# Gathered rows two heads at a time, with running sums in one PSUM bank that attention gives up

## The chip, the cores and the metric

The kernel runs on one core of one Trainium2 chip. A core has five engines with their own instruction queues: PE (TensorE, matrix products), DVE (VectorE), ACT (ScalarE), POOL (GpSimd) and SP (which here only starts plain transfers). They share SBUF (128 partitions) and PSUM (8 banks of 128 x 512 fp32, here `ps[0]` to `ps[7]`), and signal each other through semaphores. The metric is the time of one execution on the device in microseconds (us), lower is better.

## The reference, cut to what matters

Four layers of a graph network, each with a mixing step and a feed-forward step, run over 64 graphs of 128 nodes with 128 features. The change touches only the feed-forward step of the third layer, a product-key memory with causal attention over what it looks up: every node picks 16 rows for each of 8 heads out of tables of 8 x 16,384 rows, sums them with weights, and the sums serve as keys and values.

```
def _L2_ffn_ref(x, Wq_pk, pk_keys, Wq, keys_table, values_table, Wo):
    q = (x @ Wq).reshape(b, n, HEADS, DIM) * DIM ** (-0.5)
    kv_scores, indices = _pk(x, Wq_pk, pk_keys)
    ind = indices + offsets[None, None, :, None]
    k = jnp.einsum('bnhk,bnhkd->bnhd', kv_scores, keys_table[ind])
    v = jnp.einsum('bnhk,bnhkd->bnhd', kv_scores, values_table[ind])
    sim = jnp.einsum('bihd,bjhd->bhij', q, k)
    sim = jnp.where(causal, sim, neg)
    attn = jax.nn.softmax(sim, axis=-1)
    out = jnp.einsum('bhij,bjhd->bhid', attn, v)
    return out.transpose(0, 2, 1, 3).reshape(b, n, HEADS * DIM) @ Wo
```

## The kernel before

The 64 graphs go through in 16 groups of 4 graphs (a graph is one "tile" of 128 nodes). `one_pass` is a software pipeline over the groups: in pass i the first six steps (up to the search for indices) run for group i, the gather and the attention for group i-1, and the last layer for group i-2. 16 of the 18 passes gather, all but the first and the last; the passes in the middle are a hardware loop. A pass ends with a barrier of all engines.

In a gathering pass POOL runs `gather_pool` and nothing else: 512 indirect DMAs (L1123), one after the other. Each reads one column of 128 indices out of `idx_cur` and fetches 128 table rows of 1 KB (128 key and 128 value elements, side by side) into one of 24 slots of `ring` in SBUF. There are 128 of them for each of 4 tiles (8 heads x 16 rows). Gather n waits until the sum of gather n-24 is done (`sums_done`), since it reuses that slot.

DVE adds each row to its head's running sum (`sum_dve`, n is the same number): L1141 multiplies the first row of a head (k = 0) by its weight column and writes `kv`; L1144 does `kv = ring * weight + kv` for the other 15 (`scalar_tensor_tensor`, 128 x 256 fp32). `kv` lies in SBUF and holds two tiles. The order before is k outside and the 8 heads inside, so a sum depends on the one 8 places earlier. DVE also does the vector work of all other stages. The place of the sums among that work is written out by hand: `fill(n)` in the code of a stage moves the sums on by a fixed pace, and `sums((t + 1) * PER_TILE)` finishes tile t before its attention. This order does not depend on how fast anything is.

Attention of a tile (`attend_pe`, `attend_act`, `attend_dve`) runs in two halves of 4 heads, with three banks named for each half in `at_bank`: the first for queries and later for transposed weights, the second for keys and later for the output, the third for scores. `ps[7]` was the scores bank of the first half, and held the projection `y` at the end; nothing else in the kernel uses it.

Of the kernel before, what the change touches and what calls it, by code (L numbers as in the profile page):

```python
# [23 lines left out]
ALU = mybir.AluOpType  # L24
# [3 lines left out]
P = 128  # L28
# [6 lines left out]
HEADS = 8  # L35
TOPK = 16
# [3 lines left out]
RING = 24  # L40
PER_TILE = HEADS * TOPK
# [55 lines left out]
def build(nc, x_d, adj_d, table_d, wbig_d, cols_d, rows_d, b2_d, out_d):  # L97
# [3 lines left out]
    with ExitStack() as ctx:  # L101
# [28 lines left out]
        def W(name, a=0, n=None):  # L130
            o, size = woff[name]
            return wbig[:, o + a:o + (size if n is None else a + n)]
# [22 lines left out]
        ring = sb("ring", [P, RING, 2 * P])  # L155
        kv = sb("kv", [P, 2, HEADS, 2 * P])
# [40 lines left out]
        ps = [ctx.enter_context(nc.psum_tensor(f"ps{k}", [P, 512], F32))[:] for k in range(8)]  # L197
# [149 lines left out]
        def mm(out, lhsT, rhs, start, stop):  # L347
            return nc.tensor.matmul(out, lhsT, rhs, start=start, stop=stop, skip_group_check=True)  # L348
# [5 lines left out]
        def chunk(ap, k, n=P):  # L354
            return ap[:, k * n:(k + 1) * n]
# [756 lines left out]

        def gather_pool(pool):
            for n in range(GRAPHS * PER_TILE):
                t, k, h = n // PER_TILE, n % PER_TILE // HEADS, n % HEADS
                if n % PER_TILE == 0 and t >= 2:
                    pool.wait_ge(LATE[2].sem, LATE[2].at(("idx", t)))
                if n >= RING:  # L1120
                    pool.wait_ge(sums_done, n - RING + 1)
                c = t * PER_TILE + h * TOPK + k
                pool.indirect_dma_start(ring[:, n % RING, :], None, table_d,  # L1123
                                        bass.IndirectOffsetOnAxis(idx_cur[:, c:c + 1], 0))\
                    .then_inc(ring_full[n % RING], 16)

            pool.wait_ge(sums_done, GRAPHS * PER_TILE)
            pool.dma_reset(range(ring_full[0].num, ring_full[-1].num + 1))

        def sum_dve(dve, n, old):  # L1130

            t, k, h = n // PER_TILE, n % PER_TILE // HEADS, n % HEADS
            c = t * PER_TILE + h * TOPK + k
            w = wgt_cur[:, c:c + 1]
            acc = kv[:, t % 2, h, :]
            dve.wait_ge(ring_full[n % RING], 16 * (n // RING + 1))
            if k == 0:
                reader = t - 2 + old
                if reader >= 0 and t >= 1:
                    dve.wait_ge(AT[0].sem, AT[0].at("o1", reader))  # L1140
                nc.vector.tensor_scalar(acc, ring[:, n % RING, :], w, None, ALU.mult).then_inc(sums_done, 1)  # L1141
            else:
                dve.wait_ge(sums_done, n - HEADS + 1)
                nc.vector.scalar_tensor_tensor(acc, ring[:, n % RING, :], w, acc, ALU.mult, ALU.add)\  # L1144
                    .then_inc(sums_done, 1)

        at_buf = [(at_q, at_k, at_s), (tmp[0], tmp[1], tmp[2])]
        at_bank = [(5, 6, 7), (1, 2, 3)]  # L1150

        def attend_pe(pe, turn, t, xq, before):

            Pe, A, D = AT
            if turn >= 1:
                pe.wait_ge(D.sem, D.at("x", turn - 1))
            for steps_before, last in before:
                pe.wait_ge(steps_before.sem, steps_before.at(last))
            for f in range(2):
                q, k, _ = at_bank[f]  # L1160
                for j in range(4):
                    ins = mm(chunk(ps[q], j), chunk(W("wq"), 4 * f + j), xq, True, True)
                ins.then_inc(Pe.sem, 1)
            if t is not None:
                pe.wait_ge(sums_done, (t + 1) * PER_TILE)
            slot = GRAPHS - 1 if t is None else t
            for f in range(2):
                for j in range(4):
                    ins = nc.tensor.transpose(chunk(ps[at_bank[f][1]], j), kv[:, slot % 2, 4 * f + j, 0:P], ident)
                ins.then_inc(Pe.sem, 1)  # L1170
            for f in range(2):
                q, k, _ = at_buf[f]
                pe.wait_ge(A.sem, A.at(f"k{f}", turn))
                for j in range(4):
                    ins = mm(chunk(ps[at_bank[f][2]], j), chunk(q, j), chunk(k, j), True, True)
                ins.then_inc(Pe.sem, 1)
            for f in range(2):
                pe.wait_ge(D.sem, D.at(f"p{f}", turn))
                for j in range(4):
                    ins = nc.tensor.transpose(chunk(ps[at_bank[f][0]], j), chunk(at_buf[f][2], j), ident)  # L1180
                ins.then_inc(Pe.sem, 1)
            for f in range(2):
                pe.wait_ge(A.sem, A.at(f"pT{f}", turn))
                for j in range(4):
                    ins = mm(chunk(ps[at_bank[f][1]], j), kv[:, slot % 2, 4 * f + j, P:2 * P], chunk(at_buf[f][0], j),
                             True, True)
                ins.then_inc(Pe.sem, 1)
            for f in range(2):
                pe.wait_ge(A.sem, A.at(f"o{f}", turn))
                for j in range(4):  # L1190
                    h = 4 * f + j
                    ins = mm(ps[7][:, 0:P], chunk(at_buf[f][1], j), chunk(W("wo"), h), h == 0, h == HEADS - 1)
            ins.then_inc(Pe.sem, 1)

        def attend_act(act, turn):
# [22 lines left out]
        def attend_dve(dve, ch, turn, x, fill):  # L1218
            Pe, A, D = AT
            fill(10)  # L1220
            for f in range(2):
                w, hs = at_buf[f][2], slice(4 * f, 4 * f + 4)
                dve.wait_ge(Pe.sem, Pe.at(f"s{f}", turn))
                ch.link(nc.vector.tensor_tensor(v4(w), v4(ps[at_bank[f][2]]),
                                                causal.unsqueeze(1).to_broadcast([P, 4, P]), ALU.add))
                nc.vector.tensor_reduce(at_max[:, hs], v4(w), AXX, ALU.max, negate=True).then_inc(D.sem, 1)
                fill(1)
            for f in range(2):
                w, hs = at_buf[f][2], slice(4 * f, 4 * f + 4)
                dve.wait_ge(A.sem, A.at(f"e{f}", turn))  # L1230
                ch.link(nc.vector.reciprocal(at_sum[:, hs], at_sum[:, hs]))
                nc.vector.tensor_tensor(v4(w), v4(w), at_sum[:, hs].unsqueeze(2).to_broadcast([P, 4, P]), ALU.mult)\  # L1232
                    .then_inc(D.sem, 1)
                fill(1)
            fill(12)
            dve.wait_ge(Pe.sem, Pe.at("y", turn))
            nc.vector.tensor_tensor(x, x, ps[7][:, 0:P], ALU.add).then_inc(D.sem, 1)
            dve.wait_ge(D.sem, D.at("x", turn))


# [306 lines left out]
```

## Time and profile before

| | |
|---|---|
| time, median of 3 runs | 10988.02 us (10987.12 to 10988.55) |
| time of the profiled execution | 10973.91 us |
| span in its trace | 10972.1 us |
| busy share of the span: PE, DVE, ACT, POOL | 45%, 70%, 21%, 72% |
| L1123 on POOL: 8192 gathers | 7901.7 us busy |
| L1144 on DVE: 7680 sums | 3476.3 us busy |

The span is the time from the first to the last instruction in the trace; the 1.8 us around it are the rest of that execution's time. An engine counts as busy while an instruction of it runs; waiting and the step from one instruction to the next do not count. A share of 72% on POOL is therefore no proof that POOL had time left.

### The profile page before, as it was taken

How to read it: one execution, taken by the hardware profiler on the slowest of the kernel's cores; microseconds unless marked ns; L12 is line 12 of the kernel's file. 1: busy time of each engine (PE TensorE's matmuls, PEld its weight loads, DVE VectorE, ACT ScalarE, POOL GpSimd, SP SyncE). 2: the span in 40 equal slices, each digit the busy share in tenths (PEclk: the TensorE clock that was granted, in tenths of full speed). 3: DMA queues.
4: the chain of work that ended last, by engine and by line, in shares of the span. 5: the costliest groups of instructions: out<-in, count | busy, mean ns of one | idle time of the engine just before them, and what ended most of it. 6: DMA issues, size and time to landing. Idle time of an engine off the chain costs nothing. (4 is left out here: it accounts for less than half of the span.)

```text
span 10972.1 us, 94667 instructions
## 1 busy us (share of the span) xinstructions
PE 4988.6 (45%) x21440; PEld 3377.2 (31%) x21440; DVE 7654.5 (70%) x28283; ACT 2358.4 (21%) x4413; POOL 7903.6 (72%) x8205
## 2 busy tenths in 40 slices
PE   6432545354454535445364454535445364454205
PEld 3221333242333323323232333323323233333104
DVE  4775686777768676686777768676686777768634
ACT  2211222122222212222122222212222122222102
POOL 0577777777777777777777777777777777777774
PEclk7655667576666667666576666667666576666657
DMA  1233333333333333333333333333333333333332
GB/s 47 80 103 105 103 105 103 104 104 104 104 104 104 104 104 104 104 105 103 104 104 104 104 104 104 104 104 104 104 104 103 104 104 104 103 103 104 104 105 62
DMA packets 419804, 1106.17 MB, mean 101 GB/s; under 512 B 131897, under 2 KB 156609, under 8 KB 418754
## 3 DMA queue, kind: packets, MB, share of 16 engines
q0 software_dynamic: 393216, 1074.27, 34.1%
q1 hardware_dynamic: 25922, 24.91, 0.7%
q14 instruction: 478, 3.92, 0.1%
q8 instruction: 188, 3.08, 0.1%
HBM read 1094.46 MB, written 4.19 MB: 100 GB/s over the span
## 5 line engine op out<-in xcount | busy, mean ns | idle before, releaser
L1123 POOL DMA_INDIRECT ring<-in_table_dram,idx_cur x8192 | 7901.7, 965 | 2950.5 <-issue 2465.8
L1144 DVE SCALAR_TENSOR_TENSOR kv<-ring,wgt_cur,kv 128x256 f32<-128x256 f32 x7680 | 3476.3, 481 | 2316.5 <-DMA ring<-in_table_dram,idx_cur 2275.3
L348 PE MATMUL ps<-wbig,tmps 128*128 128x128 f32 (+1 forms) x8832 | 1267.2, 326 | 998.9 <-ACT tmps L968 761.7
L348 PEld LDWEIGHTS ps<-wbig,tmps 128*128 128x128 f32 (+1 forms) x8832 | 1205.7, 236 | 1602.1 <-ACT tmps L968 944.1
L348 PE MATMUL ps<-xnT,wbig 128*128 128x512 f32 (+2 forms) x1248 | 928.3, 842 | 55.6 <-ACT xnT L338 43.2
L344 PE MATMUL ps<-ident,xn 128*128 128x128 f32 x512 | 142.5, 433 | 1237.4 <-DVE xn L325 1237.4
L528 ACT ACTIVATE tmps<-ps,cols 128x512 f32<-128x512 f32 x608 | 417.8, 687 | 1099.2 <-PE ps L348 1099.2
L348 PE MATMUL ps<-xnT_mid,wbig 128*128 128x128 f32 x768 | 176.5, 423 | 874.4 <-DVE place L1012 592.5
L1141 DVE TENSOR_SCALAR kv<-ring,wgt_cur 128x256 f32<-128x256 f32 x512 | 180.3, 357 | 446.7 <-DMA ring<-in_table_dram,idx_cur 432.2
L344 PEld LDWEIGHTS ps<-ident,xn 128*128 128x128 f32 x512 | 91.3, 216 | 1268.7 <-DVE xn L325 1264.6
L348 PEld LDWEIGHTS ps<-xnT_mid,wbig 128*128 128x128 f32 x768 | 165.1, 326 | 885.7 <-issue 873.1
L973 ACT COPY simb<-ps 128x512 f32<-128x512 f32 x256 | 137.4, 589 | 1164.8 <-DVE place L1012 1102.0
L348 PE MATMUL ps<-xq_last,wbig 128*128 128x128 f32 x256 | 59.9, 428 | 688.3 <-issue 457.4
L348 PE MATMUL ps<-at_k,wbig 128*128 128x512 f32 x512 | 301.9, 675 | 121.9 <-DVE at_k L550 121.9
L348 PE MATMUL ps<-at_q,wbig 128*128 128x512 f32 x512 | 309.9, 698 | 63.0 <-DVE at_q L550 63.0
L1199 ACT ACTIVATE at_q<-ps 128x512 f32<-128x512 f32 x64 | 38.2, 597 | 1382.4 <-PE ps L348 1382.4
L348 PE MATMUL ps<-tmps 128*128 128x128 f32 x1280 | 230.9, 341 | 226.5 <-DVE tmps L840 176.1
L1063 DVE TENSOR_TENSOR simb<-ps,tmps 128x1600 f32<-128x1600 f32 (+1 forms) x192 | 327.7, 1707 | 2.3
L1066 DVE TENSOR_REDUCE tmps<-simb 128x32 f32<-128x1600 f32 (+1 forms) x192 | 326.6, 1701 | 0.2
L348 PEld LDWEIGHTS ps<-xnT,wbig 128*128 128x128 f32 (+2 forms) x1248 | 255.3, 248 | 227.3 <-issue 108.3
L348 PE MATMUL ps<-tmps,wbig 128*128 128x512 f32 x480 | 300.7, 738 | 14.6 <-DVE tmps L1274 14.6
L539 DVE SCALAR_TENSOR_TENSOR x_cur<-ps,sml,x_cur 128x128 f32<-128x128 f32 x896 | 251.7, 344 | 59.2 <-PE ps L348 47.9
(252 smaller groups left out, 9085.6 us busy)
## 6 DMA issues: line engine op xcount, KB each, us to landing
ring<-in_table_dram,idx_cur POOLq DMA_INDIRECT x8192, 2.8
wbig<-in_wbig_dram SPq DMA_DIRECT2D x1, 10027.0 KB, 29.7
x_cur<-in_x_dram SPq DMA_DIRECT2D x16, 256.0 KB, 4.1
adj_row<-in_adj_dram SPq DMA_DIRECT2D x16, 256.0 KB, 5.1
out_dram<-x_old SPq DMA_DIRECT2D x16, 256.0 KB, 3.1
wbig<-in_wbig_dram SPq DMA_DIRECT2D x1, 1793.5 KB
cols<-in_cols_dram SPq DMA_DIRECT2D x1, 202.5 KB
rows<-in_rows_dram SPq DMA_DIRECT2D x1, 2.6 KB
```

The lines of the kernel that those rows point to most:

```text
L344: ins = nc.tensor.transpose(tok(ps[0], g), tok(xn, g), ident)
L348: return nc.tensor.matmul(out, lhsT, rhs, start=start, stop=stop, skip_group_check=True)
L528: nc.scalar.activation(hidden[n % 3], ps[n % 2], ACT.Gelu, bias=C(bias, n)).then_inc(A.sem, 1)
L539: ins = nc.vector.scalar_tensor_tensor(tok(x, g), tok(ps[2 + e % 2], g), sml[4][:, g, e:e + 1], tok(x, g), ALU.mult, ALU.add)
L973: ins = nc.scalar.copy(simb[:, b % 2, 4 * hh:4 * hh + 4, :], v4(ps[2 + hh]))
L1063: ch.link(nc.vector.tensor_tensor(look, code[:, hs, 0:n].unsqueeze(2).to_broadcast(shape), posf[:, hs, ks].unsqueeze(3).to_broadcast(shape ...
L1066: ch.link(nc.vector.tensor_reduce(fidx[:, hs, ks], look, AXX, ALU.min, apply_absolute_value=True))
L1123: pool.indirect_dma_start(ring[:, n % RING, :], None, table_d, bass.IndirectOffsetOnAxis(idx_cur[:, c:c + 1], 0))\
L1141: nc.vector.tensor_scalar(acc, ring[:, n % RING, :], w, None, ALU.mult).then_inc(sums_done, 1)
L1144: nc.vector.scalar_tensor_tensor(acc, ring[:, n % RING, :], w, acc, ALU.mult, ALU.add)\
L1199: nc.scalar.mul(at_buf[f][0], ps[at_bank[f][0]], float(P) ** -0.5).then_inc(A.sem, 1)
```

## The change

The number n of a gather now stands for another row. `row_of` goes through a tile in four pairs of heads: 32 rows for heads 0 and 1, taken in turn, then 32 for heads 2 and 3, and so on. Both `gather_pool` and `sum_dve` use it. The two running sums of a pair live in the two halves (256 columns each) of `ps[7]`. Only the last row of a head (k = 15) writes its result to `kv` in SBUF. Each sum now waits for the one two places before it, as that is its own head's, or the one that emptied its half of the bank. The wait for an earlier attention to have read `kv` moves from the first row of a head to the last.

Attention puts its scores in the banks of the queries (5 and 1) and the projection `y` in bank 6.

```
+        def row_of(n):
+            pair, r = n % PER_TILE // (2 * TOPK), n % (2 * TOPK)
+            return n // PER_TILE, r // 2, 2 * pair + r % 2, r % 2

         def gather_pool(pool):
             for n in range(GRAPHS * PER_TILE):
-                t, k, h = n // PER_TILE, n % PER_TILE // HEADS, n % HEADS
+                t, k, h, half = row_of(n)
...
         def sum_dve(dve, n, old):
-            t, k, h = n // PER_TILE, n % PER_TILE // HEADS, n % HEADS
+            t, k, h, half = row_of(n)
             c = t * PER_TILE + h * TOPK + k
             w = wgt_cur[:, c:c + 1]
-            acc = kv[:, t % 2, h, :]
+            acc, out = chunk(ps[7], half, 2 * P), kv[:, t % 2, h, :]
             dve.wait_ge(ring_full[n % RING], 16 * (n // RING + 1))
+            if n >= 2:
+                dve.wait_ge(sums_done, n - 1)
             if k == 0:
+                nc.vector.tensor_scalar(acc, ring[:, n % RING, :], w, None, ALU.mult).then_inc(sums_done, 1)
+            elif k < TOPK - 1:
+                nc.vector.scalar_tensor_tensor(acc, ring[:, n % RING, :], w, acc, ALU.mult, ALU.add)\
+                    .then_inc(sums_done, 1)
+            else:
                 reader = t - 2 + old
                 if reader >= 0 and t >= 1:
                     dve.wait_ge(AT[0].sem, AT[0].at("o1", reader))
-                nc.vector.tensor_scalar(acc, ring[:, n % RING, :], w, None, ALU.mult).then_inc(sums_done, 1)
-            else:
-                dve.wait_ge(sums_done, n - HEADS + 1)
-                nc.vector.scalar_tensor_tensor(acc, ring[:, n % RING, :], w, acc, ALU.mult, ALU.add)\
+                nc.vector.scalar_tensor_tensor(out, ring[:, n % RING, :], w, acc, ALU.mult, ALU.add)\
                     .then_inc(sums_done, 1)
...
-        at_bank = [(5, 6, 7), (1, 2, 3)]
+        at_bank = [(5, 6, 5), (1, 2, 1)]
...
-                    ins = mm(ps[7][:, 0:P], chunk(at_buf[f][1], j), chunk(W("wo"), h), h == 0, h == HEADS - 1)
+                    ins = mm(ps[6][:, 0:P], chunk(at_buf[f][1], j), chunk(W("wo"), h), h == 0, h == HEADS - 1)
...
-            nc.vector.tensor_tensor(x, x, ps[7][:, 0:P], ALU.add).then_inc(D.sem, 1)
+            nc.vector.tensor_tensor(x, x, ps[6][:, 0:P], ALU.add).then_inc(D.sem, 1)
```

In the order in which DVE's instructions stand, the sums of the first tile of the first gathering pass show what moves. A row has the line, the operation, its output and inputs, the shape, and the semaphores that it waits for. Before, the eight first rows of the heads stand together, and then come the accumulating sums, which read and write `kv`:

```order
L1141 TENSOR_SCALAR kv<-ring,wgt_cur 128x256 [waits ring_full5]
L1141 TENSOR_SCALAR kv<-ring,wgt_cur 128x256 [waits ring_full6]
L1141 TENSOR_SCALAR kv<-ring,wgt_cur 128x256 [waits ring_full7]
L1144 SCALAR_TENSOR_TENSOR kv<-ring,wgt_cur,kv 128x256 [waits sums_done,ring_full8]
L1144 SCALAR_TENSOR_TENSOR kv<-ring,wgt_cur,kv 128x256 [waits sums_done,ring_full9]
L1144 SCALAR_TENSOR_TENSOR kv<-ring,wgt_cur,kv 128x256 [waits sums_done,ring_full10]
```

Now the same engine, at the end of the first pair of heads of that tile (slots 5 to 10 of the ring, second time round):

```order
L445 TENSOR_TENSOR tmps<-tmps,adjT 128x512 [waits l0gnn_act]
L1147 SCALAR_TENSOR_TENSOR ps<-ring,wgt_cur,ps 128x256 [waits sums_done,ring_full5]
L1153 SCALAR_TENSOR_TENSOR kv<-ring,wgt_cur,ps 128x256 [waits sums_done,ring_full6]
L1153 SCALAR_TENSOR_TENSOR kv<-ring,wgt_cur,ps 128x256 [waits sums_done,ring_full7]
L1145 TENSOR_SCALAR ps<-ring,wgt_cur 128x256 [waits sums_done,ring_full8]
L1145 TENSOR_SCALAR ps<-ring,wgt_cur 128x256 [waits sums_done,ring_full9]
L1147 SCALAR_TENSOR_TENSOR ps<-ring,wgt_cur,ps 128x256 [waits sums_done,ring_full10]
```

The first rows of a head (now L1145) come two at a time, the running sum (`ps`) is read and written in PSUM (L1147), and the last row of each head (L1153) moves it to `kv`. DVE has 3075 rows in both programs, and other stages' instructions (as L445) stand between the same sums by number as before. POOL's 512 gathers of a pass and PE's rows stand in the same order in both.

## Rows read from the trace of the kernel before

**Rows 1.** The profile's page: the span, and busy time of each engine

```profile
span 10972.1 us, 94667 instructions
PE 4988.6 (45%) x21440; PEld 3377.2 (31%) x21440; DVE 7654.5 (70%) x28283; ACT 2358.4 (21%) x4413; POOL 7903.6 (72%) x8205
```

**Rows 2.** Waits: who waited for whom, total us, times, longest us

```profile
POOL ring L1123 <- issue: 2465.8, 6601, 338.5
DVE kv L1144 <- DMA ring<-in_table_dram,idx_cur: 2275.3, 3062, 3.0
...
POOL ring L1123 <- DVE kv L1144: 479.5, 1574, 0.3
```

**Rows 3.** Groups by line and shape: count, busy us, mean ns, idle before, releasers

```profile
L1123 POOL DMA_INDIRECT ring<-in_table_dram,idx_cur x8192 | 7901.7, 965 | 2950.5 <-issue 2465.8 <-DVE kv L1144 479.5 <-DVE kv L1141 5.2
L1144 DVE SCALAR_TENSOR_TENSOR kv<-ring,wgt_cur,kv 128x256 f32<-128x256 f32 x7680 | 3476.3, 481 | 2316.5 <-DMA ring<-in_table_dram,idx_cur 2275.3 <-DVE x_old L1278 3.3 <-DVE x_mid L1237 0.6
...
L1141 DVE TENSOR_SCALAR kv<-ring,wgt_cur 128x256 f32<-128x256 f32 x512 | 180.3, 357 | 446.7 <-DMA ring<-in_table_dram,idx_cur 432.2 <-issue 11.3 <-PE ps L348 0.9
```

**Rows 4.** Line L1123 alone: ns min/median/max, first and last start (us)

```profile
L1123 POOL DMA_INDIRECT ring<-in_table_dram,idx_cur x8192: 940/946/1679, 341.3 to 10853.9; - x200
```

**Rows 5.** Busy us (instructions) of PE, PEld, DVE, ACT, POOL in one pass

```profile
4947.27:5606.27 659.00, 314.55 (x1342) 211.78 (x1342) 476.87 (x1767) 147.61 (x276) 494.83 (x512) 0.67 0.36 104
```

**Rows 6.** Timeline, both ends of that pass: start, us, instruction [idle before <-releaser]

```profile
4947.27 0.94 POOL L1123 DMA_INDIRECT ring<-in_table_dram,idx_cur  x1 [8.42 <-issue]
...
5599.63 0.48 DVE L1144 SCALAR_TENSOR_TENSOR kv<-ring,wgt_cur,kv 128x256 f32<-128x256 f32 x1 [0.80 <-DMA ring<-in_table_dram,idx_cur]
...
5606.27 0.94 POOL L1123 DMA_INDIRECT ring<-in_table_dram,idx_cur  x1 [8.50 <-issue]
```

**Rows 7.** Timeline: gathers that begin under a sum, the first and the last

```profile
376.25 2.06 DVE L1144 SCALAR_TENSOR_TENSOR kv<-ring,wgt_cur,kv 128x256 f32<-128x256 f32 x5
...
376.49 1.05 POOL L1123 DMA_INDIRECT ring<-in_table_dram,idx_cur  x1 [0.30 <-issue]
...
10802.00 2.45 DVE L1144 SCALAR_TENSOR_TENSOR kv<-ring,wgt_cur,kv 128x256 f32<-128x256 f32 x6
...
10803.60 1.27 POOL L1123 DMA_INDIRECT ring<-in_table_dram,idx_cur  x1 [0.30 <-DVE kv L1144]
```

**Rows 8.** Timeline: gathers that begin under DVE instructions with an operand in PSUM

```profile
447.08 2.35 DVE L539 SCALAR_TENSOR_TENSOR x_cur<-ps,sml,x_cur 128x128 f32<-128x128 f32 x8
447.79 0.95 POOL L1123 DMA_INDIRECT ring<-in_table_dram,idx_cur  x1 [0.30 <-issue]
...
449.35 1.81 DVE L1063 TENSOR_TENSOR simb<-ps,tmps 128x1600 f32<-128x1600 f32 x1
450.29 0.95 POOL L1123 DMA_INDIRECT ring<-in_table_dram,idx_cur  x1 [0.30 <-issue]
...
9824.68 1.12 DVE L539 SCALAR_TENSOR_TENSOR x_cur<-ps,sml,x_cur 128x128 f32<-128x128 f32 x4
9825.09 0.95 POOL L1123 DMA_INDIRECT ring<-in_table_dram,idx_cur  x1 [0.30 <-DVE kv L1144]
```

**Rows 9.** Groups by line and shape on DVE, operands in PSUM (ps) and SBUF

```profile
L1232 DVE TENSOR_TENSOR at_s<-at_s,at_sum 128x512 f32<-128x512 f32 x64 | 44.3, 692 | 2.2
...
L1224 DVE TENSOR_TENSOR at_s<-ps,causal 128x512 f32<-128x512 f32 x64 | 43.8, 684 | 7.7 <-PE ps L348 7.5
...
L1035 DVE TENSOR_TENSOR ps<-ps,cols 128x400 f32<-128x400 f32 x64 | 36.8, 576 | 0.1
...
L441 DVE SCALAR_TENSOR_TENSOR tmps<-ps,bn_scale,xnT 128x512 f32<-128x512 f32 x16 | 12.0, 751 | 81.8 <-PE ps L348 81.8
```

**Rows 10.** Timeline: a gather, its sum, and the gather that reuses its slot

```profile
5091.62 0.94 POOL L1123 DMA_INDIRECT ring<-in_table_dram,idx_cur  x1 [0.30 <-issue]
...
5101.83 0.87 DVE L1144 SCALAR_TENSOR_TENSOR kv<-ring,wgt_cur,kv 128x256 f32<-128x256 f32 x2
...
5122.23 0.95 POOL L1123 DMA_INDIRECT ring<-in_table_dram,idx_cur  x1 [0.30 <-issue]
```

## The prediction

> **What bounds the kernel now.** I read the page first, then the waits, the groups of instructions, and stretches of the timeline. The page shows no engine over 72% [rows 1], which looks like a kernel without a bound. The waits correct that. POOL's idle time before its gathers is 2465.8 us under "issue" (nothing that the profile shows held it) and 479.5 us after a sum; but the longest of the second kind is 0.3 us, and it is paid 1574 times [rows 2]. A gap of 0.30 us stands before nearly every gather, whatever it is put down to [rows 7, 8]: it is the step from one indirect DMA to the next. So 8192 gathers at a mean of 965 ns [rows 3] and some 0.305 us between them fill POOL's time. One pass shows it: 512 gathers, 494.83 us busy, in 659.00 us [rows 5]; 512 x 0.305 = 156 us are steps, and 8.5 us lie at the barrier between two passes [rows 6]; that adds up to the 659. 16 such passes reach from 341.3 to 10853.9 us [rows 4], 96% of the span.
>
> DVE is the follower: it waits 2275.3 us for gathered rows [rows 2], and the last sum of a pass starts on a wait for its row, 6.6 us before the next pass's first gather [rows 6]. Nothing that DVE does late delays the end. What counts is how long a gather takes on POOL.
>
> **What lengthens a gather.** The median is 946 ns, the mean 965, the maximum 1679 [rows 3, 4]. 8192 x 0.946 = 7749.6 us, so 7901.7 - 7749.6 = 152 us are excess over the median. To see whose they are I set each gather against DVE's instruction at its start. A sum runs from 376.25 (five in 2.06 us, so one every 0.395 us if the last takes 0.48; the first ends at 376.73). The gather at 376.49 takes 1.05 instead of 0.946: 0.10 us more, and 376.73 - 376.49 - 0.10 = 0.13 us. In the run from 10802.00 the fifth sum ends at 10802.00 + 4 x 0.394 + 0.48 = 10804.06; the gather at 10803.60 takes 0.33 us too long, and 10804.06 - 10803.60 - 0.33 = 0.13 again [rows 7]. So a gather that begins while a sum runs stands still until that sum ends, and the first 0.13 us are free. These two are the first and the last of 753 gathers whose excess ends so, to within 0.03 us, with a sum (L1144); added up, their excess is 108.9 us, 0.145 us each. The other 43 us are spread over gathers lengthened beside other DVE instructions, which stay as they are.
>
> Not every DVE instruction does this. Under L539 on `x_cur`, a `scalar_tensor_tensor` like the sum but with one of its tensors in PSUM, 56 gathers began with at least 0.15 us of it still to run, the first at 447.79 and the last at 9825.09: both took 0.95 us, and none of the 56 more than 0.96. (Under L539 on `x_old` some are longer, where L550 stands right behind it, which reads and writes SBUF alone.) Under L1063 (one input in PSUM, 1.81 us) the gather at 450.29 took 0.95 us as well [rows 8]. What holds a gather is a DVE instruction with two tensors in SBUF.
>
> **The change part by part.** *The running sum in PSUM.* L1147 (14 of 16 rows) and L1153 (the last) read one tensor from SBUF (`ring`) and one from PSUM, and a weight column from SBUF, the same kinds of operands as L539. By rows 8 they hold nothing: minus 108.9 us. From both sides: nothing, if the sums still hold gathers, and 152 us, if every hold went. I take the 108.9, since L539 is the nearest row, less a little: the 753 gathers set free can meet another instruction, as the other 7439 do at 43 / 7439 = 0.006 us each, some 4 us. That leaves 105 us.
>
> *The sums' own time.* The trace has no sum of this form. An input in PSUM costs nothing visible: 128 x 512 takes 684 ns with it and 692 without [rows 9]. With PSUM as input and output 128 x 400 takes 576 ns; between 692 and 576 lie 112 elements, 1.04 ns each, which is the rate of DVE, so no fixed cost is added either. `scalar_tensor_tensor` with one tensor in PSUM takes 751 ns for 512 elements [rows 9]; minus 256 x 1.04 that is 485 against 481 now [rows 3]. The first row of a head (L1141, 357 ns) may rise to the 481 of the others: 512 x 0.124 = 63 us of DVE in all, 4 us in a pass. I cost both at nothing, because DVE waits 2275.3 / 8192 = 0.28 us per sum for its row. Without that cover each 0.1 us per sum would cost 819 us. The Trainium skill, "VectorE: DVE Perf Modes", section on the TRN2 errata, gives a fixed 120 cycles for a source in PSUM against 58 in SBUF; that would be an estimated 65 ns more per sum. The 684 against 692 ns of rows 9 contradict it here, and 65 ns would fit under the cover too, so that the sum stays the same by either.
>
> *The shorter dependence.* Each sum now waits for the one two places before it. In a run one starts every 0.395 us and takes 0.48 [rows 7], so the sum two places back ended 0.79 - 0.48 = 0.31 us earlier: no wait. Behind a sum that did wait would stand the rest of DVE's queue and, through `sums_done`, the gather 24 places on. The widest lag that I found is the gather at 5091.62, whose sum starts at 5101.83; the slot is free at 5102.31 and wanted at 5122.23 [rows 10], 19.9 us later. So POOL does not feel it.
>
> *The order of rows, and the moved wait.* POOL issues the same 512 gathers per pass, of the same size. The wait for attention's read of `kv` comes 30 or more sums later than before; it can only be met sooner. Nothing.
>
> *Attention's banks.* Scores go where the queries were, but PE already waits for the copy of the keys, which ACT makes after it has read the queries. Transposed weights overwrite scores that DVE has turned into weights, for which PE waits as before; `y` takes a bank whose reader it waits for anyway. No wait is added, and attention runs beside POOL's gathers. A lengthening of it would have to exceed DVE's wait of 2275.3 / 16 = 142 us per pass before it delayed all sums, and the 19.9 us of the ring locally.
>
> Sum: 10973.9 - 105 = 10869 for an execution like the profiled one; this stands 14.1 us under the median of the runs, so 10988 - 105 = 10883 us there, -0.96%.
>
> **The rivals.** *The sums still hold the gathers*, because what counts is that they read the ring and the weight column in SBUF. Then nothing changes: 10988 us. Against it are the 56 gathers under L539, which reads a column and a tensor from SBUF too. A rule of the Trainium skill would give the same result in another way: "SBUF — State Buffer", section "Who interferes with whom", infers that a two-input `tensor_tensor` takes only the read side of the port pair shared with GpSimd and that generating descriptors needs the write side, so such an instruction would not have stopped a DMA to begin with. Rows 7 disagree with that for these indirect gathers, which read their indices from SBUF; the same section says in general that two SBUF inputs on DVE contend with a GpSimd instruction that reads SBUF, and with that they agree.
>
> *All holds go or shift away.* With a steady beat of 946 + 305 ns, the sums, which start when rows land, would always fall at the same point of a gather, and other DVE work, which follows them, too: up to 152 us, 10836. Against it: DVE's other holders stand between sums at places that follow no beat.
>
> *DVE becomes the bound.* If a sum waited for its predecessor's write to PSUM, so that each took longer, the cover of 0.28 us would go first. From there on POOL waits for slots. At 0.30 us more per sum: (0.30 - 0.28) x 8192 = 164 us for the excess, less the 105 won: 11047 us, slower. Against it: the 576 ns for an instruction that reads and writes PSUM, and 0.31 us to spare in a run [rows 7, 9].
>
> **How the numbers follow.** The forecast, sums no longer hold gathers and the others about as before: 0.85, 10870 to 10897. No change: 0.06. All holds gone: 0.06, 10836. DVE as bound: 0.03. Faster by over 0.2% (22 us, about what a measurement of this kernel can tell from no change) is the first and third, 0.91; same 0.06; slower 0.03. The range from 10860 to 10900 holds the forecast with the unknown shifts of the others' holds: from 128 us won, half way to all holds gone, to 88, where a fifth of the sums' share comes back as holds by others.
>
> **What would show it.** L1123's mean falls from 965 to about 952 ns, its median stays at 946, and POOL's busy time falls to some 7797 us. A pass shrinks from 659.0 to about 652.4 us; the 0.30 us steps and the 8.5 us at the barrier stay. No gather over 0.96 us begins under L1147 or L1153. L1147 and L1153 take about 0.48 us, L1145 between 0.36 and 0.48. I am wrong if gathers under those lines are still long, if other DVE lines now hold more of them, or if POOL shows gaps over 0.31 us inside a pass.

## The result and the profile after

The changed kernel takes 10849.33 us (median of 4 runs, 10846.49 to 10854.18), the kernel before 10987.57 us (4 runs, 10982.54 to 10988.55): a ratio of 0.9874, 95% interval 0.9859 to 0.989. It is faster by 138 us where 105 were forecast; the range ended at 10860, so the time lies 11 us below it. The sign and the place are those of the prediction, the size is not.

The profiled executions stand 10973.91 against 10846.49 us, 127.4 us apart. This is the pair whose traces can be compared, so it is the 127.4 that has to be found in them. First the page of the changed kernel, which answers to [rows 1]:

```profile
span 10844.6 us, 94826 instructions
...
PE 4965.3 (46%) x21440; PEld 3367.2 (31%) x21440; DVE 7695.2 (71%) x28283; ACT 2359.0 (22%) x4413; POOL 7780.2 (72%) x8205
```

POOL lost 123 us of busy time and DVE gained 41; POOL's share stayed at 72%, because the span shrank with it. The groups by line and shape of the changed kernel (count, busy us, mean ns, idle before, releasers; the L1123 of [rows 3] is now L1128, and the sum is three lines):

```profile
L1128 POOL DMA_INDIRECT ring<-in_table_dram,idx_cur x8192 | 7778.2, 949 | 2949.4 <-issue 2461.8 <-DVE ps L1147 426.1 <-DVE ps L1145 33.2
L1147 DVE SCALAR_TENSOR_TENSOR ps<-ring,wgt_cur,ps 128x256 f32<-128x256 f32 x7168 | 3252.9, 484 | 2115.5 <-DMA ring<-in_table_dram,idx_cur 2073.1 <-DVE x_old L1287 3.0 <-DVE x_mid L1246 0.5
...
L1153 DVE SCALAR_TENSOR_TENSOR kv<-ring,wgt_cur,ps 128x256 f32<-128x256 f32 x512 | 240.0, 477 | 217.7 <-DMA ring<-in_table_dram,idx_cur 215.6
...
L1145 DVE TENSOR_SCALAR ps<-ring,wgt_cur 128x256 f32<-128x256 f32 x512 | 238.5, 482 | 263.6 <-DMA ring<-in_table_dram,idx_cur 261.7
```

The reader is to set the first of these rows beside the first of [rows 3]: the same 8192 gathers, 7901.7 to 7778.2 us of busy time, and the same idle time before them (2950.5 and 2949.4 us). So 123.5 of the 127.4 us are gathers that became shorter, on average by 15 ns. The steps between them did not change. The rest is 1.1 us of idle time and 3.0 us after the last gather.

Line L1128 alone (ns min/median/max, first and last start), and the waits of POOL and DVE (total us, times, longest):

```profile
L1128 POOL DMA_INDIRECT ring<-in_table_dram,idx_cur x8192: 940/946/1804, 342.5 to 10729.5; - x200
```

```profile
POOL ring L1128 <- DVE ps L1147: 426.1, 1399, 0.3
...
DVE ps L1147 <- DMA ring<-in_table_dram,idx_cur: 2073.1, 2823, 2.9
```

The median stays 946 ns [rows 4]: an undisturbed gather costs what it cost, and there are fewer disturbed ones. No gather waits longer for a sum than the step of 0.3 us. One pass of the changed kernel (busy us of PE, PEld, DVE, ACT, POOL), and both ends of the barrier behind it:

```profile
4890.40:5541.00 650.60, 310.25 (x1342) 209.93 (x1342) 479.27 (x1767) 147.99 (x276) 486.62 (x512) 0.67 0.37 105
```

```profile
5534.48 0.48 DVE L1153 SCALAR_TENSOR_TENSOR kv<-ring,wgt_cur,ps 128x256 f32<-128x256 f32 x1 [0.76 <-DMA ring<-in_table_dram,idx_cur]
...
5541.01 0.94 POOL L1128 DMA_INDIRECT ring<-in_table_dram,idx_cur  x1 [8.33 <-issue]
```

650.60 against 659.00 us [rows 5], of which 494.83 - 486.62 = 8.2 are POOL's busy time; the barrier is 8.33 us where it was 8.50 [rows 6]. Last, gathers that begin under L1147, in the timeline (start, us), to be set against [rows 7]. Here and below, a gather is counted under an instruction when it begins at least 0.10 us after that instruction's start and at least 0.15 us before its end, and as lengthened when it takes over 0.96 us. By this count 816 gathers begin under L1147; these are the first and the last:

```profile
377.49 1.26 DVE L1147 SCALAR_TENSOR_TENSOR ps<-ring,wgt_cur,ps 128x256 f32<-128x256 f32 x3
377.73 0.95 POOL L1128 DMA_INDIRECT ring<-in_table_dram,idx_cur  x1 [0.30 <-issue]
...
10681.03 2.27 DVE L1147 SCALAR_TENSOR_TENSOR ps<-ring,wgt_cur,ps 128x256 f32<-128x256 f32 x5
...
10681.97 0.95 POOL L1128 DMA_INDIRECT ring<-in_table_dram,idx_cur  x1 [0.30 <-DVE ps L1147]
```

Both take 0.95 us under a sum. Of the 816, four are longer (1.06 us at most), and in each of those L829, which reads and writes SBUF alone, starts some 0.5 us after the gather (last section). By the same count, L1144 of the kernel before lengthened 640 gathers of 640.

The margin at the front is needed, which the prediction's rule (a gather that begins while a sum runs stands still) did not have. With 0.15 us or more of an L1144 still to run, 958 gathers began by the recorded starts, and 738 were lengthened; the other 220 all began in the first 0.08 us of the sum. One of them, in the timeline of the kernel before:

```profile
821.51 0.48 DVE L1144 SCALAR_TENSOR_TENSOR kv<-ring,wgt_cur,kv 128x256 f32<-128x256 f32 x1 [0.69 <-DMA ring<-in_table_dram,idx_cur]
821.54 0.94 POOL L1123 DMA_INDIRECT ring<-in_table_dram,idx_cur  x1 [0.30 <-issue]
```

**Where the 123.5 us came from.** I gave each gather's time above 946 ns to the DVE instruction that was running when the gather began. The prediction had asked instead which instruction the hold *ended* with. Sums of these, in us:

| trace | above the median | began and ended under a sum | began under a sum, went on under another | began under other instructions |
|---|---|---|---|---|
| before | 152.0 | 109.1 | 7.8 | 37.5 |
| after | 28.6 | 0 | 0.6 | 32.7 |

(The columns miss the total by -2.4 and -4.7 us, the scatter of undisturbed gathers about their median.) Sums gave back 116.9 - 0.6 = 116.3 us, others 4.8, and the scatter 2.3, together the 123.4 that the rows show.

The 7.8 us are some 19 gathers like this one, in the timeline of the kernel before:

```profile
5200.16 1.27 DVE L1144 SCALAR_TENSOR_TENSOR kv<-ring,wgt_cur,kv 128x256 f32<-128x256 f32 x3
5201.02 1.37 POOL L1123 DMA_INDIRECT ring<-in_table_dram,idx_cur  x1 [0.30 <-issue]
...
5201.35 0.22 DVE L1057 TENSOR_SCALAR tmps<-tmps 128x128 f32<-128x128 uint32 x1
```

The gather is 0.42 us too long. The third sum ends at 5201.43 and accounts for some 0.28 of that; the SBUF instruction L1057 stands right behind the sums, and the hold went on through it: 5201.35 + 0.22 = 5201.57, and 5201.57 - 5201.02 - 0.13 = 0.42. The prediction's count, which looked for excess that ended *with a sum*, left such gathers among "the other 43 us". In the changed kernel the sum no longer starts the hold, and nearly the whole of it is gone (0.6 us in the table).

### The profile page after: what moved, and what is told of

Same layout as the page of the kernel before. It is cut to its first block and busy times, and to the rows that moved or that the text cites. A ratio compares the mean times of both kernels' runs of the same rounds, so it can differ in the third digit from the quotient of the medians.

```text
span 10844.6 us, 94826 instructions
## 1 busy us (share of the span) xinstructions
PE 4965.3 (46%) x21440; PEld 3367.2 (31%) x21440; DVE 7695.2 (71%) x28283; ACT 2359.0 (22%) x4413; POOL 7780.2 (72%) x8205
## 5 line engine op out<-in xcount | busy, mean ns | idle before, releaser
L1128 POOL DMA_INDIRECT ring<-in_table_dram,idx_cur x8192 | 7778.2, 949 | 2949.4 <-issue 2461.8
L1147 DVE SCALAR_TENSOR_TENSOR ps<-ring,wgt_cur,ps 128x256 f32<-128x256 f32 x7168 | 3252.9, 484 | 2115.5 <-DMA ring<-in_table_dram,idx_cur 2073.1
L1145 DVE TENSOR_SCALAR ps<-ring,wgt_cur 128x256 f32<-128x256 f32 x512 | 238.5, 482 | 263.6 <-DMA ring<-in_table_dram,idx_cur 261.7
L1153 DVE SCALAR_TENSOR_TENSOR kv<-ring,wgt_cur,ps 128x256 f32<-128x256 f32 x512 | 240.0, 477 | 217.7 <-DMA ring<-in_table_dram,idx_cur 215.6
```

The costliest lines, as they stand in the source:

```text
L1153: nc.vector.scalar_tensor_tensor(out, ring[:, n % RING, :], w, acc, ALU.mult, ALU.add)\
```

## The experiments

My theory was the prediction's: a gather stands still while a DVE instruction with two tensors in SBUF runs, and moving the running sum to PSUM lets go of those that begin under a sum. The rivals were the change's other parts (order of rows, dependence of two sums, moved wait, banks), and for the missing 33 us a spread between executions or an undercount.

**The same two kernels again.** No edit.

> The kernel before once more, for the spread between executions. The first profiled execution of it took 10973.9 us, 14 us less than the median of its other runs, and the prediction took the cost of the holds from it. If executions differ in how often a gather falls on a two-input DVE instruction (theory S, spread of the holds), this profile's L1123 busy time differs from 7901.7 us by about as much as its time differs from 10973.9. Rival: the 14 us lie outside the gathers; then L1123 stays within 2 us of 7901.7 whatever the time. Time by both: 10975 to 10990 us.

> The changed kernel once more, for a narrower interval than 0.9859 to 0.989 and a second profile. Theory S: time 10846 to 10855 us, a spread smaller than that of the kernel before, since most of what varies (holds under sums) is gone; L1123 busy 7775 to 7785 us. Rival (the spread has another cause): the spread stays as wide as that of the kernel before.

> The changed kernel a third time, beside the next two on the same chip: 10850 to 10857 us, L1128 busy 7778 to 7781 us.

Before again: 10983.69 us, ratio 0.9997 (0.9988 to 1.0006). After again: 10855.08 us, 0.9881 (0.9865 to 0.9896), and 10858.29 us, 0.9885 (0.9869 to 0.9902). In the same order the gather rows:

```profile
L1123 POOL DMA_INDIRECT ring<-in_table_dram,idx_cur x8192 | 7905.8, 965 | 2952.6 <-issue 2465.4 <-DVE kv L1144 481.8 <-DVE kv L1141 5.5
```

```profile
L1128 POOL DMA_INDIRECT ring<-in_table_dram,idx_cur x8192 | 7780.9, 950 | 2952.9 <-issue 2475.4 <-DVE ps L1147 417.7 <-DVE ps L1145 31.7
```

```profile
L1128 POOL DMA_INDIRECT ring<-in_table_dram,idx_cur x8192 | 7779.6, 950 | 2950.9 <-issue 2467.2 <-DVE ps L1147 424.0 <-DVE ps L1145 33.8
```

The gain is 126 to 138 us in three comparisons, so the first was at its upper end; but all three are above 105. The holds repeat: 107.0 + 8.4 us under sums in the second trace of before, 0.3 and 0.4 in the two of after. In every pairing of these traces the gathers' busy time falls by 120.8 to 127.6 us, so the spread between executions explains part of the miss at most. The profiled execution of before was a quick one (10973.9; this repeat's is 10982.8), and of the 8.9 us between these two only 4.1 lie in the gathers' busy time; 2.1 are idle time before gathers, and 2.7 lie after the last gather. Theory S did not come out on the spread of times either: the third run of after reaches from 10849.71 to 10862.87 us, as wide as the kernel before beside it (10979.62 to 10988.95), and its median lies 1.3 us above the forecast.

**The change without PSUM.** The changed kernel, its running sum in an SBUF tensor of the same size: order of rows, dependence, moved wait and banks stay.

```
+        pair_acc = sb("pair_acc", [P, 2, 2 * P])
-            acc, out = chunk(ps[7], half, 2 * P), kv[:, t % 2, h, :]
+            acc, out = pair_acc[:, half, :], kv[:, t % 2, h, :]
```

> The changed kernel with its row order, its waits and attention's banks, but with the two running sums of a pair in a small SBUF tensor in place of the PSUM bank. Theory H (a gather stands still while a DVE instruction with two SBUF tensors runs): the gain is gone, 10988 us within 15, L1123 busy about 7900 us, some 750 to 800 gathers lengthened under sums. Rival O (the row order, the shorter dependence or the freed bank made the kernel faster): 10849 us, L1123 busy about 7780 us.

10984.64 us, ratio 0.9996 (0.9987 to 1.0005). Its gather row, and a gather under a sum in its timeline:

```profile
L1129 POOL DMA_INDIRECT ring<-in_table_dram,idx_cur x8192 | 7908.2, 965 | 2953.3 <-issue 2465.4 <-DVE pair_acc L1148 421.7 <-DVE pair_acc L1146 40.5
```

```profile
427.05 0.88 DVE L1148 SCALAR_TENSOR_TENSOR pair_acc<-ring,wgt_cur,pair_acc 128x256 f32<-128x256 f32 x2
...
427.21 1.15 POOL L1129 DMA_INDIRECT ring<-in_table_dram,idx_cur  x1 [0.31 <-issue]
```

All the gain is gone and the mean is back at 965 ns. All 608 gathers that began under L1148 were lengthened (640 of 640 under L1144 in the kernel before). What counts is the memory of the running sum.

**The banks alone.** The kernel before with attention's banks of the changed kernel.

```
-        at_bank = [(5, 6, 7), (1, 2, 3)]
+        at_bank = [(5, 6, 5), (1, 2, 1)]
-                    ins = mm(ps[7][:, 0:P], ...
+                    ins = mm(ps[6][:, 0:P], ...
-            nc.vector.tensor_tensor(x, x, ps[7][:, 0:P], ALU.add)...
+            nc.vector.tensor_tensor(x, x, ps[6][:, 0:P], ALU.add)...
```

> The kernel before with attention's new banks alone (scores in banks 5 and 1, the projection in bank 6, bank 7 unused); sums and row order as before. Theory H and the prediction's step on the banks: no new wait, 10986 us within 12, L1123 busy 7900 to 7910 us. Rival B (the freed bank itself helps or attention waits more): a change of over 15 us either way.

10981.24 us, ratio 1.0001 (0.9992 to 1.0011), and the gathers are busy 7902.1 us. Giving up the bank costs nothing that shows.

**Half the heads in PSUM.** The changed kernel; heads 0 to 3 keep PSUM, heads 4 to 7 use the SBUF tensor.

```
+        pair_acc = sb("pair_acc", [P, 2, 2 * P])
-            acc, out = chunk(ps[7], half, 2 * P), kv[:, t % 2, h, :]
+            acc, out = (chunk(ps[7], half, 2 * P) if h < 4 else pair_acc[:, half, :]), kv[:, t % 2, h, :]
```

> The changed kernel with the running sums of heads 0 to 3 in the PSUM bank and those of heads 4 to 7 in SBUF. Theory H: half of the sums hold gathers again, so about half of the gain is left: 10918 us within 15, L1123 busy about 7840 us, and the gathers lengthened under sums all lie under those of heads 4 to 7. Rival O: 10849 us.

10929.91 us, ratio 0.9952 (0.9939 to 0.9966): a gain of 57 us beside 132 for the whole change on the same chip, 43%. Gathers are busy 7854.1 us, where 7840 were expected: the sums of heads 4 to 7 begin some 70 us of hold, more than half of the 116.9 of the kernel before. The same line L1148 stands in the timeline in both forms, within 55 us of each other:

```profile
379.38 1.65 DVE L1148 SCALAR_TENSOR_TENSOR ps<-ring,wgt_cur,ps 128x256 f32<-128x256 f32 x4
...
379.71 0.94 POOL L1129 DMA_INDIRECT ring<-in_table_dram,idx_cur  x1 [0.30 <-issue]
...
433.50 1.08 DVE L1148 SCALAR_TENSOR_TENSOR pair_acc<-ring,wgt_cur,pair_acc 128x256 f32<-128x256 f32 x2
433.77 1.02 POOL L1129 DMA_INDIRECT ring<-in_table_dram,idx_cur  x1 [0.30 <-issue]
```

0 of 324 gathers are lengthened under the PSUM form of L1148 and 330 of 330 under its SBUF form. It is one kernel and one execution, and apart from the heads only the operand's place differs: this is the cleanest single proof of the mechanism.

**A quarter of the heads in PSUM, in the old order.** The kernel before with the new banks; heads 0 and 1 sum in PSUM. Beside the lines shown, the first row of a head now waits for the sum eight places before it.

```
+            acc = chunk(ps[7], h, 2 * P) if h < 2 else kv[:, t % 2, h, :]
+            out = kv[:, t % 2, h, :] if k == TOPK - 1 else acc
```

> The kernel before with the old row order (k outside, 8 heads inside) and the dependence of 8 places, but with the running sums of heads 0 and 1 of 8 in the freed PSUM bank, the other six in SBUF. Theory H: a quarter of the sums no longer hold gathers, about 29 us less, 10957 us within 12; hold time under sums about 88 us in place of 117, all of it under heads 2 to 7. Rival O (the order counts): no change, 10986 us.

10959.42 us, ratio 0.998 (0.9971 to 0.999): 22 us. None of the 205 gathers under the accumulating sums in PSUM is lengthened, 548 of 548 under those in SBUF are. But the six SBUF heads now hold for 102 us in all, where they held for 88 before. More gathers fell under those sums: 548, where six eighths of 640 would be 480. So the gathers lost 14.4 us of busy time against the repeat of before (7905.8 to 7891.4, in the row below), and the gain is a sixth of the whole, not a quarter. Why the sums moved against the gathers was not tried by itself.

```profile
L1123 POOL DMA_INDIRECT ring<-in_table_dram,idx_cur x8192 | 7891.4, 963 | 2949.8 <-issue 2478.3 <-DVE kv L1147 341.8 <-DVE ps L1147 122.2
```

**More of DVE's time, without a hold.** The changed kernel with one more DVE instruction ahead of each sum. It reads part of the gathered row and writes 8 values that nobody uses.

```
+        junk = sb("junk", [P, RING, 8])
+            nc.vector.max(junk[:, n % RING, :], ring[:, n % RING, 0:P])
```

> The changed kernel with one more DVE instruction in front of each sum, a search for the 8 largest of 128 elements of the row just gathered, written to a tensor that nobody reads: about 0.2 to 0.28 us more DVE work per sum (0.28 by the same operation elsewhere, standing alone), with one SBUF input. It tests the cover on which the prediction costed DVE's own time at nothing. By the prediction (0.28 us of waiting per sum, 19 us of ring to spare): POOL feels nothing, 10855 us within 15, no gap over 0.31 us inside a pass. Rival (DVE has full stretches in which the ring's margin is used up): POOL waits for slots there, 10900 to 11100 us.

10972.42 us, ratio 0.9992 (0.9983 to 1.0002): 117 us more than the repeat of the changed kernel (10855.08, on another chip), though it adds only 0.19 us per sum (in a run of sums one starts every 0.58 us instead of 0.39), less than the 0.28 us that the prediction called cover. Page, gather row, wait, and the end of a pass:

```profile
PE 4971.6 (45%) x21440; PEld 3382.1 (31%) x21440; DVE 9129.4 (83%) x36475; ACT 2360.5 (22%) x4413; POOL 7811.5 (71%) x8205
```

```profile
L1129 POOL DMA_INDIRECT ring<-in_table_dram,idx_cur x8192 | 7809.5, 953 | 3037.2 <-issue 1938.2 <-DVE ps L1149 965.6 <-DVE kv L1155 75.9
```

```profile
POOL ring L1129 <- DVE ps L1149: 965.6, 3170, 0.3
```

```profile
4936.43 0.28 DVE L1145 MAX8 junk<-ring 128x8 f32<-128x128 f32 x1
4936.64 0.45 DVE L1155 SCALAR_TENSOR_TENSOR kv<-ring,wgt_cur,ps 128x256 f32<-128x256 f32 x1
...
4943.61 0.95 POOL L1129 DMA_INDIRECT ring<-in_table_dram,idx_cur  x1 [15.68 <-issue]
```

POOL never waited for a slot beyond its 0.3 us step, so the ring did not stop it. The loss has two parts. Idle time before gathers rises by 84 us (2952.9 in the repeat of after, 3037.2 here), nearly all of it at the barriers: 15.68 us here against 8.33. The last gather of this pass ends at 4943.61 - 15.68 = 4927.93 us, and the last sum at 4937.09, 9.2 us later, one sum behind another without a wait; in the changed kernel those were 5541.01 - 8.33 = 5532.68 and 5534.96, 2.3 us. DVE works off a backlog there while POOL stands. Busy time rises by 29 us; by start these are holds under instructions other than sums (62.7 us where the two repeats of after have 29.7 and 32.9). None of the 144 gathers that began under the `max`, which has one SBUF input, is longer. DVE does become the bound, at the pass ends, well before its mean waiting time per sum is used up.

**The other holders.** The changed kernel with a PSUM operand put into lines of the layers and of attention that still held gathers: ACT writes its exponentials to a free bank, one product reads its input where PE left it, and one chain of three lines works in a bank. A part of the edit:

```
-            ch.link(nc.vector.tensor_tensor(v4(tmp[4]), v4(tmp[5]), ... ALU.mult))
+            ch.link(nc.vector.scalar_tensor_tensor(v4(tmp[4]), v4(ps[1]), 0.0, ... ALU.max, ALU.mult))
-                    ins = nc.scalar.activation(chunk(w, j), chunk(w, j), ACT.Exp, ...
+                    ins = nc.scalar.activation(chunk(ps[at_bank[f][2]], j), chunk(w, j), ACT.Exp, ...
-                nc.vector.tensor_tensor(v4(w), v4(w), at_sum..., ALU.mult)
+                nc.vector.tensor_tensor(v4(w), v4(ps[at_bank[f][2]]), at_sum..., ALU.mult)
```

> The changed kernel with one SBUF operand moved to PSUM in six more DVE instructions: the gate product of layer 1 (L847), the two softmax normalisations of the graph layers (L840, L925), that of attention (L1241), and the last two steps of the gated unit of layer 0 (L455, L456). ACT writes the exponentials to PSUM for this. In the first profile of the changed kernel the holds under these lines add up to 17 us of 33. Theory H: these 17 us go, L1128 busy about 7764 us, time 10855 - 17 = 10838 us within 10. Rival (the holds move to whatever instruction runs next): L1128 busy stays at 7778 to 7781 us, time 10850 to 10860.

> The changed kernel with six more operands in PSUM, as in the earlier run of it, where L1128 was busy 7767.8 us and one other line (the gate's last step) had risen from 0.8 to 6.5 us of holds. Theory H: 10 to 14 us less than the changed kernel beside it, about 10841 us. Rival (what is won is taken back by holds under other lines in other executions): within 5 us of the changed kernel.

10844.24 us, 0.9872 (0.9855 to 0.9888), and 10843.85 us, 0.9873 (0.9856 to 0.9889). Gathers are busy 7767.8 and 7771.2 us, some 10 less than in the changed kernel. The first median lies 11 us under the first repeat of after, which ran on another chip, and the second 14 us under the third run of after beside it; the intervals overlap. The holds of the edited lines went, but `x_cur += tmp[6]` of layer 1, the second of the four (L858 in the changed kernel), which held nothing worth counting before, now held 6.5 and 5.8 us. In most passes of the changed kernel a gather began 0.56 us after L858 had started, near its end; in the first of these two variants most began 0.06 to 0.11 us after its start. The next kernel was meant to remove that one, and moved the operand of the instruction ahead of it instead:

```
-            ch.link(nc.vector.tensor_tensor(tmp[6], xn, tmp[5], ALU.subtract))
+            ch.link(nc.vector.tensor_tensor(ps[2], xn, tmp[5], ALU.subtract))
-                ins = nc.vector.scalar_tensor_tensor(tok(tmp[6], g), tok(tmp[6], g), ...
+                ins = nc.vector.scalar_tensor_tensor(tok(tmp[6], g), tok(ps[2], g), ...
```

> The same with one more operand in PSUM, the difference in the gate of layer 1 that its last step reads, the line that took back 6.5 us. Theory H: no hold under that line, L1128 busy about 7761 us, 16 to 20 us less than the changed kernel, about 10836 us. Rival: the 6.5 us turn up under yet another line, L1128 busy 7768 us or more.

10835.68 us, 0.9865 (0.9849 to 0.9882); the hold under that addition stayed at 6.4 us, as its own operands were still both in SBUF. So the edit missed its target, and the kernel is an unintended control for the next. That its time agrees with Theory H is luck: its gathers are busy 7768.2 us, the rival's figure, and only 3.0 us less than in the kernel 8 us slower beside it. The next edit:

```
-                ins = nc.vector.scalar_tensor_tensor(tok(tmp[6], g), tok(ps[2], g), ...
+                ins = nc.vector.scalar_tensor_tensor(tok(ps[2], g), tok(ps[2], g), ...
-            nc.vector.tensor_tensor(x_cur, x_cur, tmp[6], ALU.add)
+            nc.vector.tensor_tensor(x_cur, x_cur, ps[2], ALU.add)
```

> The line that holds 6.4 us in the last two variants is the addition of layer 1's result to x (L858 in the changed kernel), not the gate's last step, whose operand the run before moved by a wrong reading of the line. Here the gate's last step writes its result to PSUM and L858 reads it there. Theory H: no hold under L858, L1129 busy about 7762 us, 10830 to 10842 us. Rival (a fixed remainder that moves on): L1129 busy 7768 us or more, the 6 us under another line.

10829.97 us (10825.53 to 10835.03), 0.9857 (0.9841 to 0.9874), the fastest version. Its gather row:

```profile
L1129 POOL DMA_INDIRECT ring<-in_table_dram,idx_cur x8192 | 7758.0, 947 | 2948.4 <-issue 2453.8 <-DVE ps L1148 430.7 <-DVE ps L1146 32.3
```

The hold under the addition is gone and 13.3 us under all other instructions are left, so the mean of 947 ns is one from the median; what holds had to give is nearly used up. It was not run beside the changed kernel. That it beats it rests on its row (7758.0 against 7778.2 to 7780.9 in three traces of after) and on its slowest run, 10835.0, lying under the fastest of after, 10846.5; the intervals of the two ratios overlap.

## Why the prediction was right in kind and wrong in size

- **What bounds the kernel** (POOL's gathers back to back): right. 123.5 of 127.4 us are gathers' busy time.
- **A gather that begins under a DVE instruction with two tensors in SBUF stands still; one with a PSUM operand holds nothing:** right but for its edges and its wording, and the half version shows it inside one kernel (0 of 324 against 330 of 330). The first 0.08 us of a sum hold nothing, and it is two tensor *inputs* in SBUF that count (last section). With the half version falls the rival "the sums still hold the gathers": the reading of the ring and of the weight column in SBUF stayed, and the holds went. The Trainium skill, "SBUF — State Buffer", section "Who interferes with whom", is borne out where it says that two SBUF inputs on DVE contend with a GpSimd instruction that reads SBUF; the inference beside it, by which descriptors would not be stopped, does not fit these gathers.
- **The size: "753 gathers ... added up, their excess is 108.9 us" and "the other 43 us ... which stay as they are", then less 4: this is the step that failed.** Sums began 116.9 us of hold, not 108.9: some 19 gathers whose hold went on under L1057 or another instruction had been put among the others by asking what ended it. And the other holds did not rise by 4 us; they fell by 5, and the scatter by 2. 105 + 8 + 9 + 2 = 124 is what the gather rows show. 1.1 us of idle time and 3.0 at the end make it 128; the 3.0 are luck: the stretch behind the last gather is 117.2 us in this trace of before and 114.2 in this one of after, but 118.2 and 121.8 in the repeats of after.
- **The level.** The 138 of the first comparison is the upper end of 126 to 138, but all three medians of after lie under 10860 us, the end of the range. Of the 33 us missed, some 19 are the step above, 4 the idle time and the end, and the other 10 the spread between executions, of which no run shows the source.
- **"DVE's other holders stand between sums at places that follow no beat":** wrong for some, and the trace of before could have told it: L847 and L456 lengthened a gather in 15 of 16 passes. L916 held the gather in 13 of 16 passes before and in none of the three traces of after, 3.3 us to nothing. The timelines of before and of after:

```profile
1279.21 0.42 DVE L916 TENSOR_SCALAR tmps<-adj_row 128x512 f32<-128x512 f32 x1
1279.23 1.21 POOL L1123 DMA_INDIRECT ring<-in_table_dram,idx_cur  x1 [0.30 <-DVE kv L1144]
```

```profile
1268.61 0.95 POOL L1128 DMA_INDIRECT ring<-in_table_dram,idx_cur  x1 [0.30 <-DVE ps L1147]
1268.65 0.42 DVE L916 TENSOR_SCALAR tmps<-adj_row 128x512 f32<-128x512 f32 x1
```

  The instruction that started 0.02 us ahead of a gather (0.02 to 0.04 in the 13 passes) now starts 0.04 us behind one, or some 0.28 us behind one in other passes, and holds nothing. The range had priced such shifts at 17 us to the losing side and 23 to the winning side; they came out winning (37.5 to 32.7 us under other instructions), on top of the chains.
- **The sums' own time:** right. 484 and 477 ns where 485 was worked out; the first row of a head went to 482, the upper bound. The 65 ns that the Trainium skill, "VectorE: DVE Perf Modes", section on the TRN2 errata, would have added are not there.
- **"DVE waits 0.28 us per sum", the cover:** not called upon, and wrong as a threshold. The extra 0.19 us per sum of the experiment cost 117 us. The mean wait is spread over a pass, and the end of a pass has none of it to give.
- **Dependence, order, moved wait, banks at nothing:** right (0.9996 and 1.0001 with the parts alone).
- **What would show it:** mean 949 ns (952 forecast), busy 7778 (7797), a pass 650.6 us (652.4), steps and barrier as they were, no wait for a slot in a pass. Against it stand the four gathers over 0.96 us under L1147.

## What to carry to other kernels

When indirect gathers fill GpSimd's time, look for those above their median, and ask which DVE instruction was running when each *began*; if it has two tensor inputs in SBUF, put one of these inputs into PSUM, and the hold goes (its output alone is not enough, see the next section); it cost DVE little here (41 us of busy time in all), and a free bank. Sort such an excess by its start, not by its end, since chains behind the start go with it. Don't read an engine's mean waiting time as cover that can be spent anywhere: look at what it has left at the ends of passes.

## What the runs showed of the hardware that was not expected

- A hold can be handed on: it lasts through DVE instructions that follow one another (1.37 us for a gather whose undisturbed time is 0.946).
- It is the inputs that decide. In the trace of before, `tensor_tensor` and `scalar_tensor_tensor` with two tensor inputs in SBUF lengthened 93 of 93 gathers besides those under sums; with one input in PSUM it was 0 of 364, leaving out L539 on `x_old`, which stands in front of L550 (see the point on L550 below). In the four variants with fewer holds L454 reads two tensors from SBUF and writes PSUM, and lengthened 9 of 9. Not every operation follows this: `FIND_INDEX8`, which reads 8 values and a row from SBUF, lengthened 0 of 116.
- A hold needs the sum to be under way: none of the gathers that began with an L1144 still to run for 0.15 us or more escaped unless they began in its first 0.08 us.
- The number of SBUF tensors alone does not decide. L1153 reads the ring and writes `kv`, both in SBUF, and holds none of the 11 gathers that began under it; L916, a `tensor_scalar` that also reads one and writes one, holds. L916 takes 0.42 us for 512 elements, less than the 512 x 1.04 = 532 ns at the rate of [rows 9]. The Trainium skill, "SBUF — State Buffer", section "Who interferes with whom", names `tensor_scalar` with `copy` and `cast` as instructions that can take a faster mode over both port pairs and then shut GpSimd out, and says that one SBUF input outside such a mode does not contend; these rows agree with both. Not every `tensor_scalar` from SBUF to SBUF holds: 37 of 72 gathers under them were lengthened in the trace of before, and what decides for all of them stays open.
- A gather meets L550 (`tensor_scalar`, 128x512, from SBUF to SBUF) a second time, and either can hold the other. In the trace of before L550 started 0.30 to 0.45 us after a gather 42 times; each time the gather was longer by as much as L550 ran past 0.83 us from the gather's start, to within 0.01 us (first pair below: 2224.47 + 0.54 - 2224.05 - 0.83 = 0.13). When L550 started 0.45 to 0.54 us after a gather, 25 times, the gather kept its time and L550 took 0.67 to 0.74 us where its median is 0.54 (second pair). The four long gathers under L1147 are long by the rule of the first pair, with L829, to within 0.01 us. The prediction's rule has neither case.

```profile
2224.05 1.08 POOL L1123 DMA_INDIRECT ring<-in_table_dram,idx_cur  x1 [0.30 <-issue]
2224.47 0.54 DVE L550 TENSOR_SCALAR at_k<-tmps,cols 128x512 f32<-128x512 f32 x1
```

```profile
1536.29 0.95 POOL L1123 DMA_INDIRECT ring<-in_table_dram,idx_cur  x1 [0.30 <-DVE kv L1144]
...
1536.74 0.74 DVE L550 TENSOR_SCALAR at_q<-tmps,cols 128x512 f32<-128x512 f32 x1
```

- Gathers and the DVE work that follows them keep a beat from pass to pass. Where holds were removed, later DVE work stood elsewhere against the gathers, by 0.07 to 0.5 us; with that, 3.3 us vanished (L916), 6.5 appeared (the addition of layer 1), and the six SBUF heads' holds grew from 88 to 102 us. No run moved the beat by itself, so that the removed holds caused the shifts is argued and not shown.
